# VectorE's order in one round: three variance steps moved between other steps of a fused layer

**Trace summary.** The page is one execution under the profiler, slowest core; times in us unless marked ns, Lnnn a source line. Parts: engine busy times, 40 slices in busy tenths (PEclk is TensorE's granted clock), DMA queues, the critical chain, the costliest instruction groups (busy, mean ns, idle before and its releaser), DMA issues. The chain is left out here.

```text
span 2645.2 us, 50188 instructions; the slowest of 8 cores (2638.0 to 2645.2 us)
## 1 busy us (share of the span) xinstructions
PE 2459.3 (93%) x17838; PEld 1017.3 (38%) x17838; DVE 2194.8 (83%) x3535; ACT 2074.7 (78%) x3800; POOL 2130.5 (81%) x1217
## 2 busy tenths in 40 slices
PE   5899999999999999999999999999999999799996
PEld 1233333333333333333333333333333333266664
DVE  4677778888888888888888888888888888789995
ACT  3677778888888888888888888888888887677774
POOL 5687779999999899989989999899999996634444
PEclk7999999999999999999999999999999999999998
DMA  8978787777766677777777777777777772445522
GB/s 209 279 233 253 231 226 195 196 196 194 191 189 183 178 189 188 190 181 187 187 191 195 196 196 195 187 186 187 192 190 188 191 188 98 147 147 196 196 98 99
DMA packets 82093, 498.57 MB, mean 188 GB/s; under 512 B 9848, under 2 KB 18092, under 8 KB 67756
## 3 DMA queue, kind: packets, MB, share of 16 engines
q1 hardware_dynamic: 81844, 495.31, 68.9%
HBM read 437.27 MB, written 51.69 MB: 185 GB/s over the span
## 5 line engine op out<-in xcount | busy, mean ns | idle before, releaser
L364 POOL TENSOR_TENSOR arena<-arena 128x896 f32<-128x896 f32 x440 | 919.9, 2091 | 251.2 <-ACT arena L615 250.2
L545 POOL TENSOR_TENSOR arena<-arena 128x896 f16<-128x896 f32 x448 | 858.4, 1917 | 24.4 <-ACT arena L627 19.3
L980 PE MATMUL banks<-arena,cw_all 64*128 64x448 f16 x7056 | 753.9, 355 | 58.1 <-DVE arena L776 58.1
L776 DVE TENSOR_TENSOR arena<-arena,banks 128x896 f32<-128x896 f32 x448 | 484.7, 1082 | 183.8 <-PE banks L980 181.8
L591 ACT CAST arena<-banks 128x448 f16<-128x448 f32 x448 | 235.2, 525 | 391.5 <-DVE banks L763 389.9
L995 PE MATMUL banks<-arena,wc_h 128*128 128x448 f16 x1792 | 487.4, 354 | 34.4 <-ACT banks L635 32.1
L980 PEld LDWEIGHTS banks<-arena,cw_all 64*128 64x128 f16 x7056 | 320.7, 94 | 464.9 <-issue 210.2
L787 DVE SCALAR_TENSOR_TENSOR arena<-arena,banks 128x896 f32<-128x896 f32 x448 | 483.2, 1079 | 9.5 <-PE banks L968 7.2
L1012 PE MATMUL banks<-arena,sel_pair 128*32 128x448 f32 x896 | 431.4, 565 | 39.7 <-DVE arena L364 17.5
L615 ACT ACTIVATE arena<-arena 128x896 f32<-128x896 f32 x448 | 420.8, 940 | 26.9 <-DMA arena<-r 19.3
L1014 PE MATMUL banks<-arena,sel_pair 128*32 128x448 f32 x896 | 432.9, 566 | 0.0
(11 more groups left out here) (140 smaller groups left out, 2932.5 us busy)
## 6 DMA issues: line engine op xcount, KB each, us to landing
arena<-x SPq DMA_DIRECT2D x64, 1792.0 KB, 10.2
arena<-r SPq DMA_DIRECT2D x124, 784.0 KB, 17.4
arena<-x SPq DMA_DIRECT2D x64, 1344.0 KB, 15.3
arena<-r SPq DMA_DIRECT2D x132, 448.0 KB, 11.9
arena<-r SPq DMA_DIRECT2D x124, 336.0 KB, 15.6
x_dram<-arena SPq DMA_DIRECT2D x8, 3136.0 KB, 20.0
arena<-x_dram SPq DMA_DIRECT2D x4, 6272.0 KB, 22.9
out_x<-arena SPq DMA_DIRECT2D x4, 6272.0 KB, 18.8
```

Of the source, the lines that this page charges most:

```text
L364: eng.tensor_tensor(low, low, two_steps(k + TN, up_at(t)), ALU.add).then_inc(s_fold, 1)
L545: pool.tensor_tensor(ul[:, t.n % USLOTS], xs[:, t.pair % XSLOTS, :, TN * t.g:TN * (t.g + 1)], uh[:, t.n % USLOTS], ALU.subtract).then_inc( ...
L776: dve.tensor_tensor(v, v, cbank[:, :, 0:TN], ALU.add).then_inc(s_x1, 1)
L980: return pe.matmul(cbank[:, i, 0:TN], w[half, tap, :], rows, start=first, stop=last)
```

**Timings so far.**

| what | before |
|---|---|
| time, median of 3 (lowest) | 2645.15 us (2643.12 us) |
| the profiled execution's own time | 2647.0 us |
| its span, slowest core | 2645.2 us (cores 2638.0 to 2645.2 us) |
| TensorE busy | 2459.3 us (93%) |
| VectorE busy | 2194.8 us (83%) |
| GpSimd busy | 2130.5 us (81%) |
| ScalarE busy | 2074.7 us (78%) |
| mean granted TensorE clock | 0.98 |

**Computes.**

```
x  = x + conv(layernorm_over_channels(x))        # x: 128 x 128 x 56 x 56, 3-tap banded conv, eps 1e-6
t  = tokens(x)                                   # 128 images, 3136 tokens, 128 channels
u  = layernorm_over_channels(t)                  # eps 1e-5
Wx = u @ W.T;  Wx = batchnorm(Wx)                # mean and variance over all 128*3136 tokens
y[s] = sigmoid(Wx[s] + y[s-1] @ V.T)             # a scan over the tokens of each image
out = t + y
```

**Modification.** In the tick before, VectorE's first variance step (sums minus the mean squared, L748) stood behind the normalization, the second (an addition to its second half, L751) behind the second norm, and the third (clip at zero and add epsilon, L757, with a subtraction ahead of it for the core's own images) behind the statistics and ahead of the sum with the convolution. Now the first and the second stand together behind the second norm, the second waiting for the first. The third stands in the next tick, between the normalization and the second norm. `norm_step(j, 1)` is called behind the normalization, `norm_step(j, 2)` behind the second norm and `norm_step(j, 3)` behind the statistics. No instruction is added or taken away.

```diff
                 at = (tick_in, gap)
-                if at == (0, 1):
+                if at == (0, 2):
                     dve.wait_ge(s_msq, n)
                     at_least(dve, s_norm, (n - 2) * NSTEPS + 2)
                     dve.tensor_tensor(var[0:64, :], sums[64:128, 0:TN], msq[0:64, n % 3], ALU.subtract).then_inc(s_sub, 1)
-                elif at == (0, 2):
                     dve.wait_ge(s_sub, 2 * n - 1)
                     dve.tensor_tensor(var[32:64, :], sums[0:32, 0:TN], var[32:64, :], ALU.add).then_inc(s_sub, 1)
-                elif at == (0, 3):
+                elif at == (1, 1):
                     dve.wait_ge(s_sub, 2 * n)
                     if 0 <= n - 3 < OWN_PAIRS:
                         dve.tensor_tensor(var[32:64, :], var[32:64, :], newton[32:64, :], ALU.subtract).then_inc(s_own_sub, 1)
                         dve.wait_ge(s_own_sub, n - 2)
                     dve.tensor_scalar(var[0:64, :], var[0:64, :], 0.0, epsc[:, 0:1], ALU.max, ALU.add).then_inc(s_var, 1)
```

**Forecast.** The prediction took TensorE to bound the pass. A gain of 1.0 us a round over 62 rounds gave 2645 - 62 = 2583 us, with a range of 2560 to 2618 us.

**After the run.** New time over old: 0.9667, so faster.

| what | before | after |
|---|---|---|
| time, median | 2654.77 us | 2561.55 us |
| time, lowest | 2643.12 us | 2548.36 us |
| ratio after/before | | 0.9667, 95% interval 0.9559 to 0.9775 |
| span of the profiled execution | 2645.2 us | 2577.2 us |

A forecast was written before the change was run, and what follows sets the result against it.

The forecast's parts named there:

- The direction and the place: TensorE, waiting for VectorE's sum and ScalarE's square, gets time back when the clip moves; chance of over 2% faster 0.66.
- the convolution's wait of about 1 us a round for the sum: TensorE's convolution waited 48.7 us for VectorE's sum over about 48 rounds; the 0.94 us in the round shown is gained whole.
- the projection's 0.57 us for ScalarE: TensorE's projection waited 25.1 us for ScalarE's square; this goes, as ScalarE starts that tick over 1 us sooner.
- What is given back: At TensorE's next first spread, 0.43 us of the 0.94 us stays as a wait for VectorE's later low half.
- the moment at which the clip meets GpSimd: Behind the next tick's normalization, the clip starts near 1431.3, just inside GpSimd's 2.06 us operation from 1431.18, ending near 1433.3.
- the one price for 62 rounds: By the convolution of the next tick each round gains 1.0 us; over 62 rounds that is 62 us.
- The first rounds: No size of their own in the prediction; one gain of 1.0 us a round was applied over 62 rounds.
- The way to the other side: Clip waits longer for GpSimd, holding logarithm, second norm, low half: TensorE regains 0.3 us a round, 2627 us; within 2%: 0.31.

**Why the prediction was right, and which of its steps were off.**

The main cause of the outcome: VectorE's clip (the third variance step, once in a round of seven ticks) stood ahead of its sum with the convolution and took 1.0 to 2.0 us there in nearly every round, because it waited for GpSimd; TensorE's next convolution waits for that sum, 0.95 us in a steady round. Moved to the next tick, where little waits for it, it left TensorE without that pause. With the clip alone moved, the cores whose clock did not fall (quiet cores; that fall is told of below) gained 70 to 77 us, from 2642 us to between 2565 and 2572 us; with the first two steps alone moved, the kernel took 2642.9 us at the lowest, as before (ratio 0.9977, 0.9944 to 1.001). The full change took 2561.6 us in the median and 2548.4 us at the lowest, the kernel before 2643.1 us at the lowest.

- **The direction and the place were right.** It was forecast that the convolution's wait of about 1 us a round for the sum and the projection's 0.57 us for ScalarE would go, and both are gone (73.8 us from 600 to 2200 us before, none of either from 600 to 2130 us after).
- **What is given back came about in the other half of the rounds than the one worked out.** For a round in which VectorE does not join its statistics ahead of the sum it was forecast that the clip would start just inside, some 0.1 us into, GpSimd's next operation, hold VectorE's second norm and its low half (the step behind it), and make TensorE's first matmul of the next tick, the first spread, wait some 0.5 us for the low half, with 1.0 us a round left. That happens in the rounds with the joining (0.53 us), which were not worked out: there the clip starts 0.4 us into the operation and takes 1.74 us, the spread waits 0.69 us, and the round went from 33.95 to 33.01 us: 0.94. With the clip instruction left out from the 14th round on, that wait was gone.
- **The step that failed is the moment at which the clip meets GpSimd, and with it the one price for 62 rounds.** In the kind of round that was worked out the clip comes not 0.1 us behind GpSimd's change of operations but 0.1 to 0.2 us ahead of it, and mostly takes 0.44 us; TensorE waits for nothing, and the round takes 32.10 us: 1.85 gained. Of the 23 rounds of that kind between 600 and 2110 us, 16 to 21 went so, by core. That the forecast 1.0 us still holds for the other kind is luck. The moment is also what the first two steps contribute: with them in their old place VectorE reaches the clip some 0.4 us later, the clip took 1.33 or 1.86 us in nearly every steady round, and these rounds took 33.0 us. By themselves they bring nothing, in company some 21 to 25 us.
- **The first rounds were sized too small.** They were taken at 1.0 us as well. In rounds 3 to 10 there is one more subtraction ahead of the clip, the convolution waited 2.03 us where the clip took 1.96, and behind some of these pauses 18 matmuls took 3.40 us instead of 1.91, at 1.2 GHz. These rounds took between 39.7 and 41.3 us before and 37.2 us after. With the old order kept in rounds 1 to 10 alone the kernel took 2571.5 us at the lowest; with the new order in them alone, 21 us less than before.
- **What kept the time near the forecast of 2583 us** is luck too: a cost that no step named. In two of the four executions some cores took about 30 us longer than the others; in the one with a trace they were granted 0.81 of the clock for 160 us from 137 us on. Without that the time is 2548 us, outside the range of 2560 to 2618; the median of 2561.6 lies in the range because it is the middle between one value and the other.
- **The way to the other side** (the clip waits even longer for GpSimd in its new place) did occur, but was cheap: in 2 of the 46 steady rounds on core 0 and 7 on core 2 the clip waited out a whole operation of GpSimd and took 2.27 us, and the round still took 33.0 us, 0.9 less than before. Before, a clip that did so took 2.8 or 3.4 us and the round 36.4.

That the clip waits for GpSimd is read from its durations: 0.43 us when free, and otherwise an end 0.2 to 0.3 us after that of a GpSimd operation, in the traces of all kernels here. No run tests it by taking GpSimd's work away. The Trainium skill, SBUF — State Buffer, section "Who interferes with whom", says that VectorE and GpSimd share a pair of ports under an exclusive lock: a VectorE operation in a 2-port mode, which `tensor_scalar` can enter, gets the pair for its whole length or waits for it, and one with two SBUF inputs contends with GpSimd operations that read SBUF. This case agrees: the clip takes 0.43 to 3.38 us, the subtraction of two SBUF operands ahead of it 0.69 to 2.22 us (core 0 after), and the first variance step (L748), which has one operand in PSUM, 625 to 628 ns in all 66 rounds.

**What to carry to other kernels.**

An instruction that has to wait for GpSimd, as the clip does here, does not cost its own length (0.44 us) but the time to GpSimd's next change of operations (1.0 to 2.0 us); put it behind the result that the fullest engine waits for, and ask at which moment of GpSimd's sequence it arrives. A forecast that hangs on 0.2 us between two engines needs both outcomes worked out, and one round of each kind before multiplying, the first ones too: here a round gained 0.9, 1.85 or 2.5 to 4 us. Two moves of which one is worth some 74 us and the other nothing were together worth 95, so a part that shows nothing alone is not proved useless.

**What the runs showed of the hardware that was not expected.**

- From about 137 us on, for 160 us, a pair of cores (0 and 1, 2 and 3, and so on) could be granted 0.81 of TensorE's clock while the others of the same die kept 1.00. Two traces show it, that of the change and that with the clip alone moved. It cost such a core about 30 us: in one execution after the change cores 2 to 5 spanned 2573.5 to 2577.2 us and the others 2540 to 2546. Three of four executions with the clip alone moved had such pairs, the kernel before had milder ones (a pair at 2660 us and a clock of 0.974 beside cores at 2642 and 0.985). The Trainium skill, TensorE: Matmul & The Clock Gate, Part 1, names a peak-current limit at 13/16 of the clock (81.2 %) that takes the whole die once a third core of it runs dense matmuls, and holds while the load lasts. The number agrees; here it met two cores at a time and ended although TensorE's load went on.
- Some pauses of TensorE of 2.0 us in the first rounds were followed by 3.4 us at 1.2 GHz, and such a pause cost more than its own length. On core 1 before, none of the pauses of 0.94 to 0.97 us from 440 to 2180 us was: the 18 matmuls behind them took 1.91 us each time.
- Moving the clip made the pass begin some 3 us later: on core 0 the first spread came at 46.4 us before and at 49.1 us after, and the first round's clip started at 37.6 us instead of 30.7. Both are late in each kernel that has the clip moved in the first round, and in no other. This is small beside the rest.
